# A convolution block and a routed feed-forward layer: expert pairs in the order of their first row, sixteen 128-row steps and 98 pairs, twelve images combined inside the pair stage, convolution sums in PSUM

**Trace summary.** One profiled execution on the slowest core, in us unless ns is written; L12 is line 12 of the kernel. 1 busy time (PEld: TensorE's weight loads), 2 busy tenths in 40 slices (PEclk: granted clock), 3 DMA queues, 4 the chain that ended last, 5 costly groups with the idle time before them and its releaser, 6 DMA issues.

```text
span 666.4 us, 13434 instructions
## 1 busy us (share of the span) xinstructions
PE 571.1 (86%) x3907; PEld 482.1 (72%) x3908; DVE 456.1 (68%) x1352; ACT 381.2 (57%) x1047; POOL 424.6 (64%) x441
## 2 busy tenths in 40 slices
PE   7999999999999984213999999999999999990654
PEld 6666666666666652203999999999999999990443
DVE  3479999889989997531666666666666666650675
ACT  2256556566656654402777787778777787870000
POOL 3007777777777777773677777777777777774000
PEclk7999999899989997655999999999999999995555
DMA  8889111111111111196233333333333333323997
GB/s 151 194 236 344 59 53 49 52 52 50 49 48 52 52 51 52 54 144 130 66 103 99 107 99 107 99 107 99 107 99 107 99 107 99 107 83 105 384 412 294
DMA packets 55030, 79.39 MB, mean 119 GB/s; under 512 B 11904, under 2 KB 39040, under 8 KB 55008
## 3 DMA queue, kind: packets, MB, share of 16 engines
q1 hardware_dynamic: 36160, 43.76, 23.8%
q0 software_dynamic: 13504, 27.88, 12.1%
q10 hardware_dynamic: 5344, 7.49, 3.7%
HBM read 40.69 MB, written 38.41 MB: 119 GB/s over the span
## 4 chain that ended last, share of the span: by engine, by line
PE 37%; POOL 27%; issue 18%; DVE 7%; DMA 7%; SPq 1%; ACT 1%; POOLq 0%; ACTq 0%; DVEq 0%
POOL sent L412 19%; PE pair L1048 15%; PE pair L1056 9%; POOL result L428 8%; DMA w<-result 5%; PE pair L1041 3%; PE pair L942 2%; PE pair L952 2%; PE pair L976 2%; PE pair L932 1%; PE pair L961 1%; DVE acc_x L681 1%; DVE idx L704 1%; ACT hs L477 1%; DVE xpad L641 1%
## 5 line engine op out<-in xcount | busy, mean ns | idle before, releaser
L428 POOL DMA_INDIRECT result<-hs,acc_x x226 | 220.7, 977 | 81.2 <-issue 64.9
L412 POOL DMA_INDIRECT sent<-rows,slot x192 | 193.6, 1009 | 87.2 <-issue 57.3
L871 DVE TENSOR_TENSOR acc_x<-xpad,pair 128x512 f32<-128x512 f32 x113 | 77.7, 687 | 93.9 <-ACT xpad L572 93.9
L1048 PE MATMUL pair<-xT_hi,wup_hi 128*128 128x256 f32 x452 | 137.7, 305 | 0.0
L1048 PE MATMUL pair<-xT_hi,wup_lo 128*128 128x256 f32 x452 | 128.2, 284 | 0.0
L1048 PE MATMUL pair<-xT_lo,wup_hi 128*128 128x256 f32 x452 | 128.2, 284 | 0.0
L1056 PE MATMUL pair<-wo_sb,acc_x 128*128 x904 | 119.1, 274 | 0.6 <-DVE acc_x L871 0.6
L952 PE MATMUL pair<-xpad,tap_diag 128*128 128x392 f32 x320 | 114.2, 504 | 1.2 <-DVE xpad L641 1.2
L1056 PEld LDWEIGHTS pair<-wo_sb,acc_x 128*128 128x128 f32 x904 | 110.6, 191 | 0.8 <-issue 0.8
L572 ACT ACTIVATE xpad<-pair 128x512 f32<-128x512 f32 x113 | 67.5, 597 | 55.6 <-PE pair L1048 54.2
L952 PEld LDWEIGHTS pair<-xpad,tap_diag 128*128 128x128 f32 x320 | 61.0, 194 | 49.8 <-DVE xpad L641 7.1
(11 more groups left out here) (163 smaller groups left out, 792.1 us busy)
## 6 DMA issues: line engine op xcount, KB each, us to landing
acc_x<-sent SPq DMA_DIRECT2D x113, 130.0 KB, 2.1
w<-result SPq DMA_DIRECT2D x32, 384.0 KB, 7.3
xres<-in_x SPq DMA_DIRECT2D x16, 392.0 KB, 3.8
out_x<-wo_sb ACTq DMA_DIRECT2D x16, 392.0 KB, 6.1
w<-in_L_ffn_w SPq DMA_DIRECT2D x2, 2048.0 KB, 14.0
result<-hs,acc_x POOLq DMA_INDIRECT x226, 2.3
sent<-rows,slot POOLq DMA_INDIRECT x192, 2.4
sent<-padrow SPq DMA_DIRECT2D x1, 1950.0 KB, 14.7
```

The lines of the kernel that those rows point to most:

```text
L412: g.indirect_dma_start(out=sent, out_offset=bass.IndirectOffsetOnAxis(ap=to[:, t, c:c + 1], axis=0), in_=from_[:, t, c, :], in_offset=None ...
L428: g.indirect_dma_start(out=result, out_offset=bass.IndirectOffsetOnAxis(ap=xd[:, v, h, P + 1:P + 2].bitcast(I32), axis=0), in_=yb[:, v, h, ...
L871: v.tensor_tensor(hh[:, (u - 1) % 2, :], sg[:, (u - 1) % 2, :], upP[(u - 1) % 2][:, 1, :], ALU.mult).then_inc(h_done, 1)
L1048: ins = t_.matmul(upP[k][:, c // 2, c % 2 * PAIR:(c % 2 + 1) * PAIR], wp[:, k, chunk], xp[:, k, :, :].rearrange("p h n -> p (h n)"), start ...
```

**Timings so far.**

| | before |
|---|---|
| median of three runs | 665.01 us |
| profiled execution: its own time beside its span | 668.26 us; span 666.4 us |
| busy: PE, PEld, DVE, ACT, POOL | 571.1, 482.1, 456.1, 381.2, 424.6 us |
| L412 POOL, token scatters | x192, 193.6 us busy, 87.2 us idle before |
| L657 DVE, one tap of half an image (128x392) | x96, mean 626 ns |
| w<-result, fetches | x32, 384 KB each, 7.3 us to landing |
| out_x<-wo_sb, stores | x16, 392 KB each, 6.1 us to landing |
| stage ends read from the trace | table 289.7 us, last token scatter 308.0 us, last result scatter 609.9 us |

**Computes.**

```python
def conv_block(x, ...):                       # NCHW, 16 x 128 x 28 x 28, float32
    h = depthwise 3x3 convolution of x, padding 1, + dw_b
    h = relu(bn1(h)); h = where(max over pixels of |h| < 4.0, 0, h)      # per image and channel
    h = 1x1 convolution, 128 -> 128, + pw_b
    h = relu(bn2(h)); h = where(max over pixels of |h| < 0.001, 0, h)
    return h

def ffn(x, wg, w0, w1, wo):                   # tokens x 128; E, K, M = 16, 2, 256
    gate_logits = x @ wg
    top_vals, top_idx = top_k(gate_logits, 2)
    top_w = softmax(top_vals)
    dense_w = sum(one_hot(top_idx, 16) * top_w[..., None], axis=-2)
    out = 0
    for e in range(16):
        h = silu(x @ w0[e]) * (x @ w1[e])
        out = out + dense_w[..., e:e+1] * (h @ wo[e])
    return out

x = x + conv_block(ln_channels(x))            # eps 1e-6
t = tokens of x                               # 16 * 784 = 12544 rows of 128
t = t + ffn(ln(t))                            # eps 1e-5
return t as NCHW
```

**Modification.** The regions and pads are 128-row units instead of pairs. Sixteen steps of one 128-row tile come first, then 98 steps of pairs, in the order of each pair's first row over all experts instead of expert by expert; tables say for every step where its rows lie, which expert it has, and, for the sixteen, whether it can be loaded before all token scatters and pads are through. The loop over groups of eight steps is written out for all 114 steps. Twelve images are fetched, summed, transposed, added and stored between the steps of pairs, each as soon as the pairs that can hold its tokens are through; four images and the last pixels of all remain behind the last pair. The residual is added in place, and the images are stored from there, by SyncE. In the token stage VectorE's taps are added in the convolution's PSUM tile instead of an SBUF tile, the next convolution waits for the first normalization to have read it, and that normalization is ScalarE's first work of a step. The pads are half as many rows. The computation of the tables is longer and isn't shown.

```diff
-REGION = TOKENS + PAIR
-PAIRS = (TOP * TOKENS + EXPERTS * (PAIR - 1)) // PAIR
+REGION = TOKENS + P
+UNITS = REGION // P
+HALVES = EXPERTS
+PAIRS = TOP * TOKENS // PAIR
+STEPS = HALVES + PAIRS
+FEWEST = (TOP * TOKENS // P - HALVES) // 2
+SPARE = 2 * (PAIRS - FEWEST) + HALVES
+CELLS = (1 + BATCH) * EXPERTS
...
+EARLY = 12
...
-        acc, x1 = acc_x1[:, 0:2, :], acc_x1[:, 2:4, :]
+        x1 = acc_x1[:, 2:4, :]
...
-        yin = w01[:, :, :, :].rearrange("p e a m -> p (e a m)")[:, 0:CB * TOP * TPI * P].rearrange(
-            "p (c k t d) -> p c k t d", c=CB, k=TOP, t=TPI)
-        ob = wo_sb[:, :, :, :].rearrange("p e c d -> p (e c d)")[:, 0:CB * PIXELS].rearrange("p (c n) -> p c n", c=CB)
-        yre = sb("yre", [REST, CB, TOP, P])
+        yin_early = rows[:, :, :, :, :].rearrange("p k t c n -> p (k t c n)")[:, 0:2 * TOP * TPI * P].rearrange(
+            "p (c k t d) -> p c k t d", c=2, k=TOP, t=TPI)
+        yin_late = w01[:, :, :, :].rearrange("p e a m -> p (e a m)")[:, 0:2 * TOP * TPI * P].rearrange(
+            "p (c k t d) -> p c k t d", c=2, k=TOP, t=TPI)
+        yre = sb("yre", [P, TOP, RTILES, P])
         ysum = cen[:, :, 0:TPI * P].rearrange("p k (t d) -> p k t d", t=TPI)
-        yrs = sb("yrs", [REST, 2, P])
+        yrs = sb("yrs", [P, RTILES, P])
...
+        late_T = [pair[1], pair[2]]
+        early_T = pair[0][:, 1, 0:HALF]
+        rest_T = pair[3][:, 0, 0:RTILES * P]
...
-        def over_pairs(eng, step, round_):
...
+        def over_steps(eng, step, load_group):
+
+            for s in range(STEPS + LAG):
                 if s % SLOTS == 0:
-                    loaded = round_(s // SLOTS, False)
-                step(s, s // SLOTS, s % SLOTS, False, loaded)
-
-        def no_load(g, loop):
-            return None
-
-        def load_table(eng_type, row, g, loop):
-
-            at = table[0:1, row, bass.ds(g * SLOTS, SLOTS)] if loop else table[0:1, row, g * SLOTS:(g + 1) * SLOTS]
+                    of_group = load_group(s // SLOTS)
+                step(s, of_group[s % SLOTS])
+
+        def place_of(s):
+
+            return (s // 2, slice(s % 2, s % 2 + 1)) if s < HALVES else ((s - HALVES) % SLOTS, slice(0, 2))
+
+        def hidden(ap, width):
+
+            return ap.rearrange("p (c n) -> p c n", c=2)[:, :, 0:width]
+
+        def tiles_of(s):
+            return 1 if s < HALVES else 2
+
+        def results_out(n):
+
+            return 16 * 2 + (n // SLOTS + 1) * 32
+
+        def needs(b):
+
+            return (TPI * TOP * P * (b + 1) + EXPERTS * (PAIR - 1)) // PAIR
+
+        def fetched_at(b):
+            return needs(b) + SLOTS - 1
...
-                              padrow[:, 2 * (first + k):2 * (first + k) + 2, :]).then_inc(pad_done, 16)
+                eng.dma_start(sent[bass.ds(at[k], P), :], padrow[:, first + k, :]).then_inc(padat_done, 16)
...
+            def load(s, row):
+                u, where = place_of(s)
+                n = tiles_of(s)
+                if s < HALVES:
                     for k in range(2):
-                        sp.wait_ge(sent_done[k], sent_of[s])
-                if not loop and s == HEAD:
-                    for k in range(2):
-                        sp.wait_ge(sent_done[k], SENT_ALL)
-                if loop or s < PAIRS:
-                    if loop or s >= SLOTS:
-                        sp.wait_ge(y_out[u], g * 32)
-                    sp.dma_start(xd[:, u, :, :], sent[bass.ds(at[u], PAIR), :].rearrange("(p h) c -> p h c", h=2)
-                                 ).then_inc(xd_in[u], 16)
-
-            over_pairs(sp, load, lambda g, loop: load_table(mybir.EngineType.SP, 0, g, loop))
-
-            for u in range(SLOTS):
-                sp.wait_ge(y_out[u], 32 * len(range(u, PAIRS, SLOTS)))
+                        sp.wait_ge(sent_done[k], row[1])
+                    sp.wait_ge(padat_done, row[2])
+                    landed = half_in[s]
+                else:
+                    if s == HALVES:
+                        for k in range(2):
+                            sp.wait_ge(sent_done[k], SENT_ALL)
+                        sp.wait_ge(padat_done, PADS_ALL)
+                    sp.wait_ge(y_out[u], results_out(s - HALVES - SLOTS))
+                    landed = xd_in[u]
+                sp.dma_start(xd[:, u, where, :], sent[bass.ds(row[0], n * P), :].rearrange("(p h) c -> p h c", h=n)
+                             ).then_inc(landed, 16)
+
             r_main = result[0:TOP * TOKENS, :].rearrange("(k n) d -> n k d", k=TOP)
 
-            def fetch(b, c):
-                sp.dma_start(yre[:, c, :, :], r_main[bass.ds(MAIN + b * REST, REST), :, :]).then_inc(y_in[c], 16)
+            def fetch(b, to):
+                if b >= 2:
+                    sp.wait_ge(ysum_done, b - 1)
                 for k in range(TOP):
-                    sp.dma_start(yin[:, c, k, :, :], result[bass.ds(k * TOKENS + b * (TPI * P), TPI * P), :]
-                                 .rearrange("(p t) d -> p t d", p=P)).then_inc(y_in[c], 16)
-
-            for b in range(CB):
-                fetch(b, b)
-            with sp.Fori(0, BATCH // CB - 1) as g:
-                for c in range(CB):
-                    sp.wait_ge(ysum_done, g * CB + c + 1)
-                    fetch(g * CB + CB + c, c)
-            for c in range(CB):
-                sp.wait_ge(stored[c], 16 * BATCH // CB)
+                    sp.dma_start(to[:, b % 2, k, :, :], result[k * TOKENS + b * (TPI * P):k * TOKENS + (b + 1) * (TPI * P), :]
+                                 .rearrange("(p t) d -> p t d", p=P)).then_inc(y_in[b % 2], 16)
+
+            def store(b, columns):
+                sp.wait_ge(o_done, b + 1)
+                sp.dma_start(ov[:, b, 0:columns], xres[:, b, 0:columns]).then_inc(stored, 16)
+
+            def load_step(s, row):
+                n = s - HALVES
+                if s < STEPS:
+                    load(s, row)
+                for b in range(EARLY):
+                    if n == fetched_at(b):
+                        fetch(b, yin_early)
+                    if n == fetched_at(b) + 9:
+                        store(b, TPI * P)
+
+            def rows_for(g):
+                cols = [load_table(mybir.EngineType.SP, row, g) for row in ((0, 3, 4) if g * SLOTS < HALVES else (0,))]
+                return list(zip(*cols))
+
+            over_steps(sp, load_step, rows_for)
+
+            for n in range(PAIRS - SLOTS, needs(EARLY)):
+                sp.wait_ge(y_out[n % SLOTS], results_out(n))
+            fetch(EARLY, yin_early)
+            for n in range(needs(EARLY), PAIRS):
+                sp.wait_ge(y_out[n % SLOTS], results_out(n))
+            for t in range(RTILES):
+                sp.dma_start(yre[:, :, t, :], r_main[MAIN + t * P:MAIN + (t + 1) * P, :, :]).then_inc(rest_in, 16)
+            fetch(EARLY + 1, yin_early)
+            fetch(EARLY + 2, yin_late)
+            fetch(EARLY + 3, yin_late)
+            for b in range(EARLY):
+                if fetched_at(b) + 9 >= PAIRS + LAG:
+                    store(b, TPI * P)
+            store(EARLY, TPI * P)
+            sp.wait_ge(rest_added, 1)
+            for b in range(EARLY + 1, BATCH):
+                store(b, PIXELS)
+            sp.wait_ge(stored, 16 * BATCH)
+            sp.wait_ge(rest_stored, 16)
...
-                a.activation(h1[:, :], acc[:, 0, :], ACT.Relu, bias=bn[:, 12:13],
+                a.activation(h1[:, :].rearrange("p (b n) -> p b n", b=2), convP, ACT.Relu, bias=bn[:, 12:13],
                              scale=bn[:, 10:11]).then_inc(h1_done, 1)
...
+                if conv_at:
+                    norm1(*conv_at)
...
-                sums = lambda k: half_of(acc[:, (REST_TAPS[h] - 1 - k) % 2, h * HALF:(h + 1) * HALF])
+                sums = half_of(convP[:, h, :])
                 t = PE_TAPS[h] + k
                 r0 = h * HALF_ROWS + t // 3
-                ins = v.scalar_tensor_tensor(sums(k), xpad[:, p, r0:r0 + HALF_ROWS, t % 3:t % 3 + WIDTH], taps[:, t:t + 1],
-                                             sums(k - 1) if k else half_of(convP[:, h, :]), ALU.mult, ALU.add)
+                ins = v.scalar_tensor_tensor(sums, xpad[:, p, r0:r0 + HALF_ROWS, t % 3:t % 3 + WIDTH], taps[:, t:t + 1],
+                                             sums, ALU.mult, ALU.add)
...
-                taps_of(1, 0, 1, 2)
+                taps_of(1, 0, 1, 2, 3)
...
-                taps_of(1, 3)
...
+            def combine(n):
+                for b in range(EARLY):
+                    if n == fetched_at(b) + 2:
+                        sum_results(b, True)
+                    if n == fetched_at(b) + 4:
+                        add_early(b, 0)
+                    if n == fetched_at(b) + 6:
+                        add_early(b, 1)
...
+                    if loop or i >= 1:
+                        pe.wait_ge(h1_done, i)
...
+            def early_back(b, h):
+                pe.wait_ge(ysum_done, b + 1)
+                if h == 1:
+                    pe.wait_ge(o_half, b + 1)
```

(129 more changed lines are left out.)

335 lines of the change are left out of this document (160 added, 175 removed).

**Predicted.** Bounds: GpSimd's scatters, then PE and GpSimd on pairs, then fetch, sum and store. PE starts at 300 us, small steps end at 329, 249 plus 6 for pairs, results at 592, tail to 611, plus 5: 616 us, range 602 to 636.

**Outcome.** Run time went down by 1.5%.

The kernel after takes 654.47 us (median of four runs), the kernel before 664.53 us beside it; the ratio is 0.9848, 95% interval 0.9822 to 0.9874. Three of the four runs took 653.33 to 655.03 us, and one, at a lower granted clock (0.70 instead of 0.90), took 761.05 us and is left out of the ratio. The prediction had 616 us with a range from 602 to 636.

A forecast was written before the change was run, and what follows sets the result against it.

The forecast's parts named there:

- The small steps: Start of the pair stage: sixteen steps of 128 rows at an estimated 1.8 us each, from 300 to 329 us.
- The pairs at their old pace plus 6 us of TensorE's transposes: Pair stage: 98 pairs take 249 us, and the transposes of twelve images add some 6 us to PE.
- Fetches in the queue ahead of a pair's rows, 5 us: Pair stage: 768 KB fetches ahead of a pair's rows in SyncE's queue cost 5 us, eight buffers hiding only part.
- The last results three steps behind, 8 us: End of the pair stage: the last results, three steps behind, end near 592 us, after last transposes at about 584.
- The tables 6 us longer and PE starting at 300 us: Before the small steps: table calculation about 6 us longer, first load near 297 us, PE starting near 300 instead of 310.
- The tail of 20 us, as 4 MB at 400 GB/s and 10 us of latency: Behind the pairs: four images and the last pixels, 10 us of transfer and some 10 of latency, instead of 55.
- The token stage unchanged: Token stage: convolution in PSUM removes no scatter; PE's new wait and the earlier norm cancel, so it ends as before.

**Why the prediction of 616 us was wrong.**

The kernel became faster, as forecast, but took 654.47 us, 38 us more than predicted and outside the range. The main cause is TensorE's clock: the sixteen small steps ran at a granted clock of 0.50, and with the clock raised to 1.00 ahead of them the kernel took 628.46 us, 26 us less. Three parts of the forecast came out near: the combining behind the pairs shrank from 55 to 18.9 us (predicted 20), the first work of the pair stage came 6.6 us earlier (predicted 10), and the token stage did not lengthen. Step by step:

- **The small steps were mis-sized, and this is the main cause.** The prediction said: sixteen steps of 128 rows at an estimated 1.8 us, from 300 to 329 us. They took from 303.5 to 358.2 us, 54.7 us, because TensorE ran them at a granted clock of 0.50; a step took 3.63 us. With thirty matmuls of 512 columns on constants ahead of them, in TensorE's wait for the first rows, the clock was up when they began; the same steps took 1.89 us and the kernel 628.46 us, 26 us less. With the small steps' up products run over 256 columns instead of 128 the clock rose among the first of them; a step took 1.98 us and the kernel 631.7 us. So the estimate was sound for the full clock, but no row stood behind it, and it did not ask for the clock of the stretch. The trace of before had the warning: the granted clock was 0.50 from 275 to 316 us, up to 6 us into its pairs, and from 275 to 310 us PE was busy for 4.2 of the 35 us. In the run with matmuls on constants PE had been busy without a gap for 5.15 us, from 294.95 to 300.1, when the clock rose from 0.50 to 1.00. But busy time as the profile prints it is not enough: in the kernel after PE was busy in all 50 us from 310 to 360, and the clock was 0.50.
- **What the low clock made of the shape.** An up product multiplies a weight tile with the rows of a step, 128 or 256 columns. At a clock of 0.50 one of 128 columns starts 0.21 us after the one before, and one of 256 columns as well (in the first pairs of the kernel before); at 1.00 both do so every 0.11 to 0.12 us. So halving the rows saved next to nothing in the up products, at either clock: a step's twelve up products take 2.60 us against a pair's 2.71 at 0.50, and 1.37 against 1.51 at 1.00. The gain of a small step at 1.00, 1.89 us against a pair's 2.54, lies mostly in the down product (0.49 us against 0.89) and the transposes.
- **The pairs at their old pace plus 6 us of TensorE's transposes.** The prediction put 255 us; 259.9 were measured, and for another reason, so that the two are close is luck. With the transposes of the twelve early images left out the kernel took 654.45 us, and with their fetches and stores left out 654.61 us: no change either time. With all of their combining left out the pairs fell to 249.0 us and the kernel to 645.41 us. By elimination VectorE's part is what remains as the cause (no run left it out alone), and it works through GpSimd, which sets the pace of this stage: its 212 scatters of results took 216.6 us with the combining and 206.9 without.
- **How VectorE holds the scatters.** VectorE splits each weight with an operation of 0.69 us that reads two SBUF tiles and writes one. Of 180 result scatters from 375 to 615 us, 33 took over 1.05 us instead of 0.97: 29 of them started while VectorE was splitting a weight, and the other 4 while it was adding two fetched results, which also reads two SBUF tiles. In the whole stage 35 were held, and each ended 0.84 us after the end of the VectorE operation that it had started beside. It matters where in the split a scatter starts: of the 31 that started 0.1 to 0.5 us into one, 28 were held. In the kernel before 90 of 226 scatters started inside a split, but 18 in its first 0.05 us and 65 in its last 0.13, and only 6 were held; there the two engines repeat one pattern every 2.54 us. The combining's additions shift VectorE against GpSimd and spoil this pattern: with the combining 35 of the 212 result scatters were held, without it 4. That the split is what holds the scatters is read from these overlaps; no run took it away.
- **Fetches in the queue ahead of a pair's rows, 5 us.** They cost nothing that shows (654.61 us without them, 653.33 to 655.03 with them). The three or four microseconds that the eight buffers were to hide were the author's estimate; no run measured them.
- **The last results three steps behind, 8 us.** From the last pair's transposes to the first fetch 15.1 us passed, as 16.4 us had before: GpSimd still had ten scatters to do. That is 7 us the sum lacked, and the row for it was in the trace of before.
- **The tables 6 us longer and PE starting at 300 us.** The tables were done at 294.5 us, 1.5 earlier than forecast; PE began at 303.5, since the first load went out 6.6 us behind the table. What of these 6.6 us is the reading of the table and what the scatters, was not separated.
- **The tail of 20 us, as 4 MB at 400 GB/s and 10 us of latency.** The rate is from the profile page of the kernel before, with 384 and 412 GB/s in two of its last three slices; the latency was an estimate. The tail took 18.9 us, but moved 4.7 MB at a mean of 250 GB/s; only the sum of the two terms is confirmed.
- **The token stage unchanged.** Right for the time: its part of the change alone, put into the kernel before, gave a ratio of 0.9981 (0.9963 to 0.9999). But with it the last token scatter started 3.35 us earlier, where the prediction had the scatters end as before.

The sum, from the forecast's 611 us before its 5 us for queues: 3.5 for the later start, 25.7 for the small steps (54.7 against 29), 12 from the first pair to the last result (275 against 263) and -1 for the tail give 651, beside a measured span of 652.1 us.

**What to carry to other kernels.**

Before work is cut into smaller matmuls behind a stretch in which TensorE waits, read the granted clock there (0.50 here) and price the small steps at it (3.63 us each here, where it was 1.89 at 1.00); if the engine must wait anyway, wide matmuls on constants in that wait cost next to nothing (the first transposes started at 304.0 us with them and at 303.5 without), and they were worth 26 us here. When two engines are full at the same pace (here TensorE and GpSimd, 2.54 us a pair), work added to a third can cost time through the engine that it holds up: look at the mean length of the scatters (1.02 us against 0.98), and not only at who waits. What is moved off the end of a kernel is worth its length minus what it does to the engine that sets the pace where it goes: here 36 us left the tail, and some 10 came back (10.9 between the first and the last pair, 9.1 in the kernel's time).

**What the runs showed of the hardware that was not expected.**

- Sixteen steps of fp32r products with 128 columns each ran for 55 us, the last 48 of them with PE shown as busy without a gap, while the granted clock stayed at 0.50, but ran on at 1.00 once it was there; with 256 columns the clock rose 3.5 us after the first product (305.8 to 309.3 us). So work that ran on at the higher clock did not reach it from the lower one.
- GpSimd's indirect scatters, 0.97 us each, took 1.05 to 1.49 us when they started beside some VectorE operations on SBUF tiles (33 of 180 from 375 to 615 us in the kernel after). In the kernel before, 42 token scatters from 60 to 260 us started while VectorE added a convolution tap with both tensors in SBUF, and 23 of them took over 1.05 us: all 23 that started 0.1 to 0.4 us into the tap, with 1.11 to 1.36 us. With the token stage's part of the change alone put into the kernel before, so that the sums lie in PSUM, 49 started beside a tap, 33 of them 0.1 to 0.45 us into it, and none was held. So for the taps the place of the sums made the difference, 23 of 42 against none of 49.
- The holding goes both ways. In the kernel before, the 18 result scatters that started in the first 0.05 us of a split were not held, and it was the split beside them that took 0.73 to 0.76 us instead of 0.69.
